# GRU outputs of edge and node summed before one product with the adjacency diagonal

## What was changed

The edge GRU's output is no longer multiplied by the diagonal and added to xT on its own. `blend` writes it, chunk by chunk, to a new buffer `edge_d` (in the place of `junk`, which is read no more by then) and signals `x_edge`. The node's `add` first adds `edge_d` to the node's output, then multiplies by the diagonal and adds to xT. TensorE spreads the diagonal for the node chunks alone. The steps at which `blend` and the node's `add` are placed stay.

```diff
--- before.py
+++ after.py
@@ -140,12 +140,12 @@
     (5, 1): [("ztok", 0)], (5, 3): [("prefix", 0)], (6, 0): [("gates", 1, 1)], (6, 2): [("mid", 1, 1)], (6, 8): [("mean", 3, 1)],
     (7, 0): [("var", 3, 1)], (7, 4): [("logits", 4)], (7, 5): [("ztok", 1)], (7, 7): [("prefix", 1)]}
 MAIN_DVE = {
-    (0, 0): [("blend", 0, 0)], (0, 4): [("add", 0, 0)], (1, 0): [("mid", 0, 1)], (1, 4): [("blend", 0, 1)], (1, 6): [("add", 0, 1)],
+    (0, 0): [("blend", 0, 0)], (0, 4): [], (1, 0): [("mid", 0, 1)], (1, 4): [("blend", 0, 1)], (1, 6): [],
     (1, 7): [("top", 1)], (2, 0): [("share", 1)], (2, 1): [("rest", 1, 0)], (2, 2): [("rest", 1, 1)], (2, 4): [("mid", 0, 2)],
-    (2, 6): [("blend", 0, 2)], (2, 7): [("add", 0, 2)], (2, 10): [("top", 2)], (3, 3): [("share", 2)], (3, 4): [("rest", 2, 0)],
-    (3, 8): [("mid", 1, 0)], (3, 10): [("rest", 2, 1)], (4, 1): [("blend", 1, 0)], (4, 4): [("add", 1, 0)], (4, 8): [("center", 3, 0)],
+    (2, 6): [("blend", 0, 2)], (2, 7): [], (2, 10): [("top", 2)], (3, 3): [("share", 2)], (3, 4): [("rest", 2, 0)],
+    (3, 8): [("mid", 1, 0)], (3, 10): [("rest", 2, 1)], (4, 1): [("blend", 1, 0)], (4, 4): [("add", 0)], (4, 8): [("center", 3, 0)],
     (5, 0): [("scale", 3, 0)], (5, 3): [("scores", 3), ("ranks", 3), ("picks", 3)], (5, 5): [("weights", 3)], (5, 7): [("slots", 3)], 
-    (6, 5): [("mid", 1, 1)], (6, 7): [("blend", 1, 1)], (6, 9): [("add", 1, 1)], (7, 1): [("center", 3, 1)], (7, 5): [("scale", 3, 1)],
+    (6, 5): [("mid", 1, 1)], (6, 7): [("blend", 1, 1)], (6, 9): [("add", 1)], (7, 1): [("center", 3, 1)], (7, 5): [("scale", 3, 1)],
     (7, 8): [("scores", 4), ("ranks", 4), ("picks", 4)], (7, 10): [("weights", 4)], (8, 1): [("slots", 4)], (8, 3): [("starts", 0)], (8, 6): [("list", 0)]}
 MAIN_ACT = [
     ("spread", 3), ("spread", 4), ("spread", 5), ("turned", 1), ("spread", 6), ("spread", 7), ("gates", 0, 1), ("spread", 8), ("new", 0, 1),
@@ -160,7 +160,7 @@
 ACT1A = {0: [("new", 1, 2)], 4: [("table",)], 7: [("table", "tanh")]}
 ACT1B = {2: [("center", 3, 2)], 4: [("var", 3, 2), ("table", "silu")], 7: [("rank", 5), ("table", "silu"), ("ztok", 2)],
          10: [("xtok", 0)], 11: [("xtok", 1)], 12: [("xtok", 2)]}
-DVE1A = {0: [("mid_n", 1, 2)], 1: [("blend", 1, 2), ("add", 1, 2)]}
+DVE1A = {0: [("mid_n", 1, 2)], 1: [("blend", 1, 2), ("add", 2)]}
 DVE1B = {2: [("center", 3, 2)], 4: [("scale", 3, 2)], 6: [("scores", 5), ("ranks", 5), ("picks", 5)], 7: [("weights", 5)], 8: [("slots", 5)],
          9: [("starts", 1)], 10: [("list", 1)]}
 DVE1B.setdefault(FETCH - AHEAD + 3, []).append(("combine",))
@@ -274,9 +274,10 @@
             [("W1f", [P, E, H0], F32), ("t_units", [P, RINGT, 2, CW], F32)],
             [("hW", [P, T, K * P], F32)],
         ])
-        (Wc, Bb, junk) = place("slotE", N * 4, [
+        (Wc, Bb, junk, edge_d) = place("slotE", N * 4, [
             [("Wc", [P, P], F32), ("Bb", [P, P], F32)],
             [("junk", [P, 2, N], BF16)],
+            [("edge_d", [P, N], F32)],
         ])
         (zeros, hTok, share_a, share_c) = place("slotK", T * P * 4, [
             [("zeros", [P, T * P], F32)],
@@ -1253,7 +1254,8 @@
             def mid(n, c):
                 at(pe, "gru_t", 2 * (n * C + c + 1))
                 new_product(n, c)
-                diagonal(n, c)
+                if n:
+                    diagonal(n, c)
 
             def gat_side(task):
                 if task[0] == "gates":
@@ -1966,14 +1968,20 @@
                 at(dve, "gru_n", g + 1)
                 link(nc.vector.tensor_tensor(d, zT[:, cols(c)], a, ALU.subtract))
                 link(nc.vector.scalar_tensor_tensor(out=d, in0=tz, scalar=1.0, in1=d, op0=ALU.add, op1=ALU.mult))
+                if n == 0:
+                    at(dve, "neg_acc", T)
+                    nc.vector.scalar_tensor_tensor(out=edge_d[:, cols(c)], in0=d, scalar=0.5, in1=a, op0=ALU.mult, op1=ALU.add).then_inc(s["x_edge"], 1)
+                    return
                 link(nc.vector.scalar_tensor_tensor(out=d, in0=d, scalar=0.5, in1=a, op0=ALU.mult, op1=ALU.add))
 
-            def add(n, c):
-                g, w = n * C + c, width(c)
-                d = GRU_BUF[n][c][3][:, 0:w]
-                at(dve, "diag_ps", g + 1)
-                link(nc.vector.tensor_tensor(d, d, GRU_BANK[n][c][4][:, 0:w], ALU.mult))
-                nc.vector.tensor_tensor(xT[:, cols(c)], xT[:, cols(c)], d, ALU.add).then_inc(s["x3_ready" if n else "x_edge"], 1)
+            def add(c):
+                w = width(c)
+                d = GRU_BUF[1][c][3][:, 0:w]
+                at(dve, "x_edge", c + 1)
+                link(nc.vector.tensor_tensor(d, d, edge_d[:, cols(c)], ALU.add))
+                at(dve, "diag_ps", c + 1)
+                link(nc.vector.tensor_tensor(d, d, GRU_BANK[1][c][4][:, 0:w], ALU.mult))
+                nc.vector.tensor_tensor(xT[:, cols(c)], xT[:, cols(c)], d, ALU.add).then_inc(s["x3_ready"], 1)
 
             def gat_side(task):
                 if task[0] == "mid":
@@ -2187,7 +2195,6 @@
                 for c in range(C):
                     mid(0, c)
                     blend(0, c)
-                    add(0, c)
                 for h in range(C * K):
                     c, k = divmod(h, K)
                     w = width(c)
@@ -2230,7 +2237,7 @@
                     if k == K - 1 and c < 2:
                         mid(1, c)
                         blend(1, c)
-                        add(1, c)
+                        add(c)
                         for task in [("center", 3, c), ("scale", 3, c)] + [(x, C + c) for x in ("scores", "ranks", "picks", "weights", "slots")]:
                             gat_side(task)
                         if c == 1:
```

## What the kernel has to compute

```python
node_support = node_adj_norm @ h
edge_output = _gru_cell(node_support, h, edge_Wih, edge_Whh, edge_bih, edge_bhh)
edge_support = _gat_head(h, node_adj_norm, edge_adj_norm, gat_W[0], gat_a[0])
for i in range(1, HEADS):
    edge_support = edge_support + _gat_head(h, node_adj_norm, edge_adj_norm, gat_W[i], gat_a[i])
edge_support = edge_support / HEADS
node_output = _gru_cell(edge_support, h, node_Wih, node_Whh, node_bih, node_bhh)
return de[:, None] * edge_output + dn[:, None] * node_output
...
# in _gru_cell
return (1.0 - z) * n + z * hstate
...
x = x + _L1_gnn_ref(_layernorm(x, axis=-1), adj, adj, ...)
```

## Where the time went without the edit

| | |
|---|---|
| runs | 525.88, 522.95, 525.76 us |
| median | 525.76 us |
| profiled execution: span | 520.2 us |
| TensorE (PE) busy | 450.7 us (87%) |
| TensorE weight loads (PEld) busy | 268.2 us (52%) |
| VectorE (DVE) busy | 342.4 us (66%) |
| ScalarE (ACT) busy | 239.3 us (46%) |
| GpSimd (POOL) busy | 69.8 us (13%) |

### One profiled run, no edit

The page is one execution under the profiler, slowest core; times in us unless marked ns, Lnnn a source line. Parts: engine busy times, 40 slices in busy tenths (PEclk is TensorE's granted clock), DMA queues, the critical chain, the costliest instruction groups (busy, mean ns, idle before and its releaser), DMA issues.

```text
span 520.2 us, 6589 instructions
## 1 busy us (share of the span) xinstructions
PE 450.7 (87%) x1892; PEld 268.2 (52%) x1892; DVE 342.4 (66%) x753; ACT 239.3 (46%) x390; POOL 69.8 (13%) x115
## 2 busy tenths in 40 slices
PE   4588598977698998998979999999988878999996
PEld 2533454544355664454644444444444556787875
DVE  0997979787648772225773887787577655744572
ACT  4987789577777552104134031222213036644441
POOL 5000000000011000000000000100600502564442
PEclk9679788989989999999999999999989999999999
DMA  8889500000000000000000000530100111122422
GB/s 282 275 265 372 238 0 0 0 1 1 0 2 1 0 2 0 1 0 3 1 0 0 1 0 31 184 111 20 45 6 1 48 43 44 53 68 64 123 68 84
DMA packets 27006, 31.70 MB, mean 61 GB/s; under 512 B 3490, under 2 KB 20591, under 8 KB 26967
## 3 DMA queue, kind: packets, MB, share of 16 engines
q1 hardware_dynamic: 25111, 27.71, 16.8%
q0 software_dynamic: 1856, 3.51, 2.0%
HBM read 19.44 MB, written 11.77 MB: 60 GB/s over the span
## 4 chain that ended last, share of the span: by engine, by line
PE 53%; DVE 25%; ACT 11%; issue 9%; POOL 1%; DVEq 0%; POOLq 0%; ACTq 0%
PE bank L1340 9%; PE bank L1149 4%; PE bank L1422 4%; PE bank L1406 4%; PE bank L1288 4%; PE bank L1407 3%; DVE pr_ring L2074 3%; PE bank L1110 2%; DVE y_units L1551 2%; PE bank L1329 2%; DVE y_units L1562 2%; PE bank L999 2%; PE bank L1413 2%; DVE hr_ring L1877 2%; DVE t_units L1557 2%
## 5 line engine op out<-in xcount | busy, mean ns | idle before, releaser
L1340 PE MATMUL bank<-pr_ring,hW 128*128 128x512 f32 (+3 forms) x198 | 94.1, 560 | 6.1 <-DVE pr_ring L2074 5.4
L2074 DVE SCALAR_TENSOR_TENSOR pr_ring<-adjT,regR,bank 128x512 f32<-128x512 f32 (+3 forms) x99 | 64.7, 680 | 35.5 <-PE bank L1329 34.0
L1340 PEld LDWEIGHTS bank<-pr_ring,hW 128*128 128x128 f32 (+1 forms) x198 | 34.4, 193 | 35.3 <-DVE pr_ring L2074 18.4
L999 PE MATMUL bank<-y_units,msg 128*128 128x512 f32 (+3 forms) x66 | 34.4, 652 | 15.1 <-DVE y_units L1572 15.0
L1110 PE MATMUL bank<-hr_ring,W2s 128*128 128x512 f32 (+1 forms) x96 | 45.3, 560 | 0.0
L1877 DVE TENSOR_TENSOR hr_ring<-hr_ring,bank 128x512 f32<-128x512 f32 (+1 forms) x48 | 29.5, 619 | 20.9 <-ACT hr_ring L796 14.9
L585 POOL DMA_INDIRECT yg<-pr_ring,goes x32 | 31.2, 976 | 50.9 <-DVE pr_ring L2113 49.0
L796 ACT ACTIVATE hr_ring<-bank,b1c 128x512 f32<-128x512 f32 (+1 forms) x48 | 29.8, 628 | 15.7 <-PE bank L972 15.7
L970 PE MATMUL bank<-zhi,W1hi 128*128 128x512 f32 (+1 forms) x48 | 35.1, 731 | 0.3 <-DVE zlo L1546 0.3
L2125 DVE TENSOR_TENSOR hbuf<-hbuf,bank 128x341 f32<-128x341 f32 x36 | 18.3, 508 | 23.9 <-PE bank L1407 21.1
L579 POOL DMA_INDIRECT xg<-rowx,slot x22 | 22.3, 1013 | 69.6 <-DVE slot L1684 63.5
(11 more groups left out here) (321 smaller groups left out, 889.9 us busy)
## 6 DMA issues: line engine op xcount, KB each, us to landing
xg<-zeros SPq DMA_DIRECT2D x1, 3575.0 KB
xg<-zeros SPq DMA_DIRECT2D x1, 3055.0 KB
wall<-in_w SPq DMA_DIRECT2D x2, 1364.0 KB
adjT<-in_adjT SPq DMA_DIRECT2D x1, 2560.0 KB
xblk<-xg SPq DMA_DIRECT2D x36, 65.0 KB
adjT<-in_adjT SPq DMA_DIRECT2D x1, 1650.0 KB
adjT<-in_adjT SPq DMA_DIRECT2D x3, 512.0 KB, 5.9
adjT<-in_adjT SPq DMA_DIRECT2D x1, 1024.0 KB
```

The source lines that it names most:

```text
L999: mm = nc.tensor.matmul(B_GNN[:, 0:w], msg[0:r, j, :], y_units[0:r, g % RINGY, i, 0:w], start=(j == 0), stop=(j == T - 1))
L1340: nc.tensor.matmul(B_ACC[:, 0:w], hW[0:r, j, k * P:(k + 1) * P], ring[0:r, 0:w], start=(k == 0 and j == 0), stop=(k == K - 1 and j == T - ...
L2074: nc.vector.scalar_tensor_tensor(out=pr_ring[0:r, 4 + p % R_RING, 0:w], in0=adjT[0:r, j, cols(c)], scalar=g_col[0:r, j, k:k + 1], in1=B_F[ ...
```

## Measured

Run time stayed within half a per cent, down by 0.36%.

| | before | after |
|---|---|---|
| median (20 runs each) | 525.44 us | 521.68 us |
| lowest to highest | 522.16 to 526.96 us | 520.96 to 525.57 us |
| span of the profiled execution | 520.2 us | 519.7 us |
| PE busy | 450.7 us (87%) | 448.4 us (86%) |
| PEld busy | 268.2 us (52%) | 265.9 us (51%) |

The ratio is 0.9964, 95% interval 0.9946 to 0.9981: about 1.9 us less, within 1%. It is not the quotient of the two medians, which lie 3.76 us apart; the two means lie 2.23 us apart. The runs of one kernel spread over 4 to 5 us, more than the whole effect, so the two medians say less than the stages of the traces do.

A forecast was written before the change was run, and what follows sets the result against it. TensorE and VectorE were taken to bound by turns between about 250 and 427 us. Savings of 4.0 less 1.2 us added gave 2.8 us at most; about three quarters, 2.1 us, gave 523.6 us, 8 in 10 between 520.8 and 526.6.

The forecast's parts named there:

- the first two diagonals: Edge diagonals of chunks 0 and 1 on TensorE, each in an unbroken TensorE chain: removal saves 0.89 us each.
- the third diagonal: Last edge diagonal on TensorE, where VectorE sets the pace, 13.27 us busy in 15.00: nothing counted.
- chunk 1's product and addition: VectorE's removed edge pair, in a VectorE-bound stretch, 12.23 us busy in 13.00, product on the chain: saves 1.3 us.
- chunk 2's pair: VectorE's removed product and addition on the chain: saves about 0.9 us; chunk 0's, behind TensorE and ScalarE, nothing.
- The allowance: With three buffers, some gain turns into waiting for the other engine: about three quarters of 2.8 us kept, 2.1 us.
- the added instruction: VectorE addition per node chunk, before the product: chunk 0 nothing, chunk 1 0.7 us, last chunk 0.5 us.
- The strongest way to the other side: Savings before 316 us vanish in the TensorE-bound stretch behind; later additions, 1.2 to 1.9 us, remain: 527.5 us.

## Afterwards

### Why the prediction was right in its time and wrong in its sizes

**The outcome.** 523.6 us was forecast from 525.76 us, 2.1 us less. The median was 521.68 us, inside the range of 520.8 to 526.6 us; the first comparison gave 0.9964, about 1.9 us less, and all runs together 1.55 us less. Direction and "within 1%" were right. That the size agreed is in part luck: the traces show 0.89 us on the path. (The prediction calls all 99 numerators 128x512; those of the last chunk, a third of them, are 330 columns wide. No term of the sum rests on it.)

**The main cause.** The saving is VectorE's product and addition per edge chunk and TensorE's spread diagonal, between the edge's first new-gate product and the node's first gates: 65.16 us before (also 65.16 in a second trace), 63.01 us after (63.00 in two more). 1.26 us of the 2.15 us is paid back by the new addition. Net, 0.89 us is shown on the path; the other 0.66 us of the 1.55 us has no cause that a trace shows.

**Step: the first two diagonals lie in TensorE's chain, so 0.89 us each.** This missed. With the spreading of the edge diagonals alone left out of the kernel before, they gave 0.28 and 0.49 us. A chain that is TensorE's shows what ended last, not how far behind the next engine was. Behind the first diagonal VectorE's reductions of the bucket sums were close: TensorE came early and waited 0.44 us for a bank. (The wait and the slower matmuls right behind it took 0.61 of the 0.89 us, by the rows of the changed kernel.) Behind the second VectorE had the new gate's arithmetic in front of the next numerators, and was the one waited for.

**Step: the third diagonal is free, as VectorE sets the pace.** Right: 0.01 us. But the reason given, VectorE busy 13.27 of 15.00 us, does not tell it, as TensorE was busy 14.02 us in the same window. What tells it is the chain of waits of the kernel before, which was VectorE's while TensorE ran this product and diagonal (304.83 to 306.01 us):

```profile
303.62 0.58 DVE regL L2054
...
304.23 0.67 DVE regR L2056
...
305.96 0.74 DVE pr_ring L2074
```

**Step: chunk 1's product and addition stand in a stretch that VectorE bounds, so 1.3 us.** Mis-sized. The stage from the new-gate product of edge chunk 1 to the gates of chunk 2 fell by 1.09 us after the change and by 0.49 us with the diagonals alone left out, so VectorE's part is 0.60 us; it is 0.60 us as well with the diagonals back in the changed kernel. The stretch was near balance, TensorE busy 12.34 us and VectorE 12.23 us in 13.00, so it was not VectorE's alone: with the pair gone, the chain of waits after the change is TensorE's from 294.10 to 301.46 us.

**Step: chunk 2's pair is worth 0.9 us, chunk 0's nothing.** The first was too large, the second nearly right: 0.64 to 0.66 us and 0.13 us. The gross saving was forecast as 4.0 us and measured as 2.15 us. The allowance for it, a quarter of the net sum, was too small: 2.1 us net forecast, 0.89 us net in the stages.

**Step: the added instruction costs nothing in chunk 0, 0.7 us in chunk 1, 0.5 us in chunk 2.** Right: 0.01, 0.73 and 0.53 us; with the addition left out of the changed kernel the last two fell back to 8.51 and 12.70 us, the values before.
**The strongest way to the other side,** that all the savings in front of 316 us vanish in TensorE's stretch behind them, did not happen: 2.15 us was still there at the node's first gates (321.06 us before), and the next stage, to the layer norm of node chunk 0, took 25.61 us for 25.60.

**Why the time agreed better than the sizes.** The forecast started from 525.76 us, the median of three runs, where 90 runs have 524.12 us. The runs spread far more than the effect: the kernel before took 521.2 to 528.5 us, and against itself gave a ratio of 1.0000 with an interval of 0.9968 to 1.0033. In the kept traces executions of one kernel differ by stretches in which TensorE's clock is at its lower level, 1.2 instead of 2.4 GHz. One execution of the changed kernel was 4 us longer than another: it had lost 3.3 us before any changed instruction, with the granted clock at 0.85 and then 0.98 where the other had 0.86 and 1.00, and 1.1 us more in a later stage without changed work. The Trainium skill, "TensorE: Matmul & The Clock Gate", Part 1, says that the clock follows recent activity and that the chip's monitor does not start with the kernel, so that the same kernel meets it in another phase each time. These traces agree in that the same work meets the lower clock in different places; the phase itself is not recorded in them.

**What stays open.** All runs together give 1.55 us with a standard error of 0.29 us, the stages 0.89 us. The difference between the kernels is largest in the first set of runs, 2.23 us (standard error 0.48 us); the two later sets together give 1.12 us (0.38 us), which agrees with the stages. The mean clock was 0.9567 for both kernels where it is recorded, which leaves out the first 20 runs of the kernel before, so more clock loss in total is not an explanation that the runs show. Nor do other kernels keep to their stages: with the diagonals alone left out the mean was 2.50 us (0.53 us) below the kernel before, where the stages give 0.78 us, with the diagonals back in the changed kernel 1.62 us (0.47 us), where they give 0.16 us, and with the added instruction left out of the changed kernel 1.44 us (0.61 us), where they give 2.15 us.

What the runs do show is how the times are spread: 40 of 90 runs of the kernel before took over 525 us, but only 4 of 44 of the changed one and 2 of 30 of the three kernels that have a part of the change. This is more than the 0.89 us shifts, and hard to put down to chance. A rival thus stands: that a changed program also meets the lower clock at places where it costs less. No run tests it. No trace was kept of a long run of the kernel before, so where those runs lose their time is not shown. One place where executions differ is the stretch between the layer norm of node chunk 1 and the node's last gates: 27.46 and 29.48 us in two traces of the kernel before, 27.85, 27.44 and 27.79 us in three of the changed one, the long value with a second half-clock stretch in it. But the changed kernel with the diagonals put back had 29.82 us there and the one with the diagonals alone left out 29.66 us, so this stretch does not explain it.

### To carry to other kernels

A link on the chain of waits is worth its length only up to the slack of the engine that comes next, that is, how far that engine's work is from being the one waited for. Here, with two engines both over nine tenths busy around one of the links, removed work that was priced at 4.0 us by its length gave 2.15 us. Instructions added in front of a consumer that waits for them, by contrast, cost their full duration here: 0.73 and 0.53 us. When the effect is below the spread of the runs, compare stages between marks of the same work, in stretches of full clock, and use the traces of a run that undoes one half.

### What the runs showed of the hardware

Stages with full clock repeat to within 0.02 us from one execution, and one chip, to the next: 30.28 and 30.28, 22.24 and 22.23, 8.50 and 8.50 us in two traces of the kernel before. In three traces of the changed kernel one stage did not: the last one, to the layer norm of node chunk 2, took 13.24, 13.24 and 13.33 us. Whole executions of the kernel before differ by 7 us. A stage without new work took 31.83 instead of 30.71 us when a half-clock stretch fell into it; the same stretch of the program had it in two of eight traces.
